# Weights quantised from sizes and signs made by ScalarE, the last unit summed in feature layout, and the first weight pack loaded from ScalarE's queue

## The chip, the cores and the metric

The kernel runs on the 8 cores of one Trainium2 chip. Each core works on its own two of the 16 sequences, and the cores exchange nothing. The time is that of the slowest core, in microseconds (us) on the device. Cores 0 to 3 lie on one die, cores 4 to 7 on the other.

A core has five engines, each with a queue of its own that is worked off in order: TensorE (PE, its weight loads shown as PEld), VectorE (DVE), ScalarE (ACT), GpSimd (POOL) and SyncE (SP), which here only issues transfers. Engines wait for each other through semaphores.

## The reference

Per sequence of 256 tokens with 128 features:

```python
xn = layernorm(x)
q, k, v = split(xn @ w_qkv.T + b_qkv)          # 16 heads of 8
q, k = rope(q), rope(k)
scores = where(causal, q @ k.T / sqrt(8), min)
ex = exp(scores - max(scores))
s = (ex / (sum(ex) + 1e-8)) @ v @ w_out.T + b_out

gamma = mean(abs(W))                            # one number for each of W1, W2
Wq = clip(round(W / (gamma + 1e-5)), -1, 1)     # each weight becomes -1, 0 or 1
h = relu(xn @ Wq1.T + b1)                       # 512 hidden features
g = silu(h @ Wq2.T + b2)
out = x + s * g
```

A weight rounds to 1 or -1 where its size is over half of gamma + 1e-5, else to 0.

## The kernel before, in words

A core holds its two sequences (batches 0 and 1) as four tiles of 128 tokens. x is normalised with tokens on partitions and transposed. Queries and keys are projected for all heads (the first batch by `project_first`, L341, the second in four pieces by `project_second`, L351, beside the first steps), turned by rope, and split in two half-precision parts that a matmul lays out by head (`stack`, L358 and L360); copies of the stacks go to SBUF (`qk_stack`), and DMAs from SP place them in `placed`. For the second batch the turning is done by GpSimd: `turn`, then `low`, the lower part, which waits for ScalarE's cast of the upper part (`high`, L955).

The main loop has 24 steps, six units for each of four groups (two batches, two halves of the heads). Each step holds, on TensorE, the first pass of a unit (L386, L387: scores with queries on partitions, into one of two banks of `scores_q`), and on VectorE its maximum (L793). After each group of six, VectorE splits the maxima into `mparts` (L800, L802), TensorE transposes them (L396), and VectorE and ScalarE copy them as a shift into `placed` (L822, L949). Eight steps behind, the second pass makes the same scores with keys on partitions (L439), ScalarE takes the exponential (L995), GpSimd zeroes what lies behind the diagonal (L1148), and TensorE weighs the values (`weigh`, L464).

The feed-forward part is laid into the steps by tables at the head of the file. The absolute sum of each weight matrix is taken by VectorE (`absolute`, L752), added over partitions by a matmul with ones (`gamma`, L597), and turned into thresholds (L757 to L761). The quantised weight is "w > t" minus "w < -t": `compare` (L769) makes `below`, `quantise` (L775 and L780) the rest. `hidden` (L565) is one of four matmul pairs, put in steps 4 to 7, each followed by a relu on ScalarE (`relu`, L971). `feed_forward` (L583, L585) comes in steps 16 to 19.

TensorE's clock is kept up by matmuls whose result nobody reads (`keep_warm`, L325): eight at the start, one more before and one after the first transposes of x, others at single steps.

The tail: the last group is weighed up to its last two-head units (`add_last_sums`, L477), copied to SBUF, turned to tokens by matmuls with the identity (L487), and the very last unit is added there, in token layout (`add_last_unit`, L496). Then come the division by the sums (L898, L900), the transposition to features (L539), the output projection (L544), the gate (L906) and the residual.

The order of work on each engine is the order in which the code stands; there is no planner.

## Time and profile before

| what | value |
|---|---|
| three runs | 63.15, 63.40, 63.44 us |
| the profiled execution's own time | 63.15 us |
| its span on the slowest core (core 0) | 61.4 us; the cores lie between 59.3 and 61.4 |
| busy share of the span | PE 87%, DVE 73%, ACT 55%, POOL 54% |
| chain that ended last, by engine | PE 60%, DVE 13%, DMA 9%, ACT 8% |

The span runs from the first to the last instruction on a core; the profiled execution's time has 1.75 us more around it. Part 2 of the profile page cuts the span of core 0 into 40 slices of 1.53 us and gives for each the busy share of an engine in tenths, and the granted TensorE clock in tenths of full speed:

```profile
PE   1999799889995699997995999999989999999520
DVE  2777708965999939879999998497789885476430
ACT  0910960879150064996996944377779288700400
PEclk9999999999999756999999999999999999999999
```

A busy TensorE is not one at full speed: its matmuls are pipelined and their ends are modelled. The chain of waits is followed back from the last instruction, at each step to what released it.

### The profile page before, as it was taken

What the parts mean: (1) busy time and instruction counts of PE and PEld (TensorE: products, weight loads), DVE (VectorE), ACT (ScalarE), POOL (GpSimd) and SP (SyncE); (2) the same over time, 40 slices, a digit from 0 to 9 for tenths busy, and PEclk for the clock granted to TensorE, in tenths of its full rate; (3) what the DMA queues carried; (4) which work ended last, traced back from release to release, by engine and by line L of the source; (5) the groups of instructions that cost most, each with busy time, mean ns of one, the idle gap of its engine ahead of it and who ended that gap; (6) DMA issues with size and microseconds to landing.
All of it is one profiled execution on the core that took longest, in us unless ns stands there. A gap on an engine that the chain in (4) does not pass through costs nothing.

```text
span 61.4 us, 1218 instructions; the slowest of 8 cores (59.3 to 61.4 us)
## 1 busy us (share of the span) xinstructions
PE 53.4 (87%) x438; PEld 32.9 (54%) x438; DVE 44.8 (73%) x101; ACT 33.6 (55%) x63; POOL 33.4 (54%) x72
## 2 busy tenths in 40 slices
PE   1999799889995699997995999999989999999520
PEld 0324377455341144685782567998564686759310
DVE  2777708965999939879999998497789885476430
ACT  0910960879150064996996944377779288700400
POOL 5887999219899948215379562422429267200020
PEclk9999999999999756999999999999999999999999
DMA  0695656700078000000059000000000000002002
GB/s 0 182 59 151 199 197 200 131 15 0 0 151 191 0 0 5 0 11 5 0 116 223 8 0 11 0 0 0 0 0 0 0 0 11 0 0 85 0 14 71
DMA packets 2556, 3.13 MB, mean 51 GB/s; under 512 B 349, under 2 KB 1526, under 8 KB 2550
## 3 DMA queue, kind: packets, MB, share of 16 engines
q1 hardware_dynamic: 2370, 2.96, 21.1%
q10 hardware_dynamic: 180, 0.10, 0.6%
q8 instruction: 3, 0.05, 0.3%
q14 instruction: 3, 0.02, 0.1%
HBM read 1.74 MB, written 0.26 MB: 33 GB/s over the span
## 4 chain that ended last, share of the span: by engine, by line
PE 60%; DVE 13%; DMA 9%; ACT 8%; issue 4%; SPq 1%; POOL 1%; POOLq 0%; DVEq 0%
PE scores_q L386 9%; PE pv L464 9%; DMA pack<-pack_in 9%; PE scores_k L439 7%; PE scores_q L341 6%; PE scores_q L387 6%; PE scores_k L565 4%; PE tail L585 3%; DVE mneg L793 3%; DVE below L769 2%; ACT hT L971 2%; DVE mparts L802 2%; ACT turned_hi L955 2%; ACT placed L949 2%; SPq L286 1%
## 5 line engine op out<-in xcount | busy, mean ns | idle before, releaser
L793 DVE TENSOR_REDUCE mneg<-scores_q 128x2 f32<-128x512 f32 (+1 forms) x24 | 16.3, 686 | 2.9 <-PE scores_q L387 2.5
L1148 POOL TENSOR_SCALAR_AFFINE_SELECT probs<-probs 128x256 f32<-128x256 f32 (+1 forms) x22 | 10.6, 485 | 11.7 <-ACT probs L995 11.3
L995 ACT ACTIVATE probs<-scores_k 128x512 f32<-128x512 f32 x22 | 12.7, 597 | 5.8 <-PE scores_k L439 5.2
L439 PE MATMUL scores_k<-placed 128*128 128x256 f16 (+1 forms) x58 | 8.1, 247 | 0.2 <-ACT probs L995 0.2
L387 PE MATMUL scores_q<-mask_bf,ident_bf 128*128 128x256 bf16 (+1 forms) x24 | 7.9, 327 | 0.0
L325 PE MATMUL pv<-warm 128*128 128x512 bf16 x11 | 5.2, 604 | 1.3 <-DVE warm L705 1.3
L464 PE MATMUL pv<-probs,vaug 128*32 128x256 f32 (+1 forms) x112 | 6.1, 332 | 0.0
L386 PE MATMUL scores_q<-qk_stack,placed 128*128 128x256 f16 (+1 forms) x40 | 6.1, 255 | 0.0
L439 PEld LDWEIGHTS scores_k<-placed 128*128 128x128 f16 x58 | 4.7, 98 | 2.0 <-issue 0.9
L971 ACT ACTIVATE hT<-scores_k,pack 128x512 f32<-128x512 f32 x4 | 2.7, 687 | 4.5 <-PE scores_k L565 4.5
L464 PEld LDWEIGHTS pv<-probs,vaug 128*32 128x32 f32 x112 | 3.1, 109 | 2.3 <-POOL probs L1148 0.7
L386 PE MATMUL scores_q<-qk_stack 32*128 32x256 f16 (+1 forms) x24 | 3.7, 258 | 0.6 <-DVE mneg L793 0.6
L1063 POOL MEMSET placed<- 128x512 f32 x8 | 3.9, 527 | 0.7 <-DVE xn L724 0.7
L822 DVE COPY placed<-misc 32x1024 f16<-32x1024 f16 x5 | 3.4, 687 | 0.9 <-PE misc L396 0.7
L386 PEld LDWEIGHTS scores_q<-qk_stack,placed 128*128 128x128 f16 x40 | 3.1, 102 | 1.8 <-issue 0.9
L341 PE MATMUL scores_q<-xnT,pack 128*128 128x256 f32 x8 | 3.6, 624 | 0.4 <-DMA pack<-pack_in 0.4
L1167 POOL TENSOR_TENSOR res<-sg,xs 128x128 f32<-128x128 f32 x1 | 0.5, 452 | 5.9 <-DVE sg L906 5.9
L949 ACT COPY placed<-misc 32x1024 f16<-32x1024 f16 x3 | 3.0, 1003 | 0.8 <-PE misc L396 0.8
L387 PEld LDWEIGHTS scores_q<-mask_bf,ident_bf 128*128 128x128 bf16 x24 | 2.4, 99 | 1.8 <-issue 1.5
L341 PEld LDWEIGHTS scores_q<-xnT,pack 128*128 128x128 f32 x8 | 2.5, 328 | 1.6 <-ACT xnT L939 1.1
L386 PEld LDWEIGHTS scores_q<-qk_stack 32*128 32x128 f16 x24 | 1.4, 98 | 3.4 <-DVE mneg L793 1.7
L325 PEld LDWEIGHTS pv<-warm 128*128 128x128 bf16 x11 | 1.4, 133 | 3.4 <-issue 2.1
(160 smaller groups left out, 116.1 us busy)
## 6 DMA issues: line engine op xcount, KB each, us to landing
placed<-qk_stack SPq DMA_DIRECT2D x8, 128.0 KB, 2.4
pack<-pack_in SPq DMA_DIRECT2D x2, 256.0 KB, 4.9
placed<-pattern_in SPq DMA_DIRECT2D x4, 128.0 KB, 2.9
pack<-pack_in SPq DMA_DIRECT2D x1, 258.0 KB, 5.2
xs<-x SPq DMA_DIRECT2D x2, 128.0 KB, 3.1
pack<-pack_in SPq DMA_DIRECT2D x1, 131.0 KB, 3.1
y<-res SPq DMA_DIRECT2D x1, 128.0 KB, 1.9
y<-res SPq DMA_DIRECT2D x1, 64.0 KB, 1.6
```

The costliest lines, as they stand in the source:

```text
L325: nc.tensor.matmul(bank, warm[:, 0:bank.shape[0]], warm[:, :], start=True, stop=True)
L341: mm = nc.tensor.matmul(first_bank[:, side, S * swapped:S * (swapped + 1)], wqk[:, 2 * side + swapped, :], xnT[:, 0, :], start=True, stop= ...
L386: nc.tensor.matmul(blocks[:, i, keys], q[:, g, queries], k[:, g, keys], start=i == 0, stop=False)
L387: nc.tensor.matmul(blocks[:, :, queries], ident_bf[:, :], mask_bf[:, :].unsqueeze(1).broadcast_to([P, heads, P]), start=False, stop=True). ...
L439: mm = nc.tensor.matmul(keys_bank(unit)[:, wide * i:wide * (i + 1)], k[:, g, keys], q[:, g, queries], start=i == 0 or not masked, stop=not ...
L464: mm = nc.tensor.matmul(bank[QUAD * g:QUAD * (g + 1), P * tile:S], values_of(T * b + tile, h, jp), p, start=tile == 0 and jp == 0, stop=ti ...
L793: nc.vector.tensor_reduce(dst, src, axis=AX_X, op=ALU.max, negate=True).then_inc(max_ready, 1)
L949: nc.scalar.copy(placed[other:other + QUAD, b, jp, m, :, :], misc[own:own + QUAD, :].bitcast(F16)[:, 0:S].unsqueeze(1).broadcast_to([QUAD, ...
L971: nc.scalar.activation(hT[:, f, :], hidden_bank(f), ACT.Relu, bias=b1[:, f:f + 1]).then_inc(h_by_act, 1)
L995: nc.scalar.activation(probs[:, n, u // 3, KINDS[u % 3], :], keys_bank(unit), ACT.Exp, scale=SCALE).then_inc(exp_ready, 1)
L1063: pool.memset(placed[:, b, jp, m, :, :].rearrange("p g s -> p (g s)").bitcast(F32), 0.0).then_inc(placed_cleared, 1)
L1148: nc.gpsimd.affine_select(out=view, in_=view, pattern=[[0, heads], [1, P]], compare_op=ALU.is_ge, fill=0.0, base=0, channel_multiplier=-1) ...
```

## The change

- **Sizes and signs.** ScalarE makes the size (`Abs`) and the sign of all weights, for the first matrix after the first two biases of step 0, for the second in steps 1 and 2. `quantise` is then one pass, (size > t) times sign, so `compare` and the threshold -t are gone, and the threshold is one instruction instead of three.
- **The second absolute sum** is the accumulated output of ScalarE's size pass, so VectorE's second `absolute` is gone. The second `gamma` and threshold move from steps 10 and 11 to step 4.
- **Quantising the first weights** moves from step 2 to step 1, and the four `hidden` pairs from steps 4 to 7 to steps 3 to 6.
- **The last unit** is added to the last sums with features on partitions, before the copy to SBUF; the step to tokens is then two plain transposes. `heads_to_tokens(2)` goes ahead of the last sums on TensorE, `normalise_heads(2)` ahead of the last copy on VectorE.
- **The first weight pack** (queries and keys) is issued from ScalarE's queue, behind the rope table, instead of from SP behind x.
- **Two warm-up matmuls** instead of one between the first transposes and the first projections.
- **GpSimd's `split_biases_rest`** goes behind the second `low`.

VectorE, from its copy of the first stack to the second half of the first six maxima (rows `mneg` are the maxima). Before:

```order
L765 CAST qk_stack<-scores_q 128x512
L793 TENSOR_REDUCE mneg<-scores_q 128x2 x2
L769 TENSOR_SCALAR below<-pack,thr 128x512
L793 TENSOR_REDUCE mneg<-scores_q 128x4
L775 SCALAR_TENSOR_TENSOR w1q<-pack,thr,below 128x512
L793 TENSOR_REDUCE mneg<-scores_q 128x2 x2
```

After:

```order
L751 CAST qk_stack<-scores_q 128x512
L773 TENSOR_REDUCE mneg<-scores_q 128x2 x2
L760 SCALAR_TENSOR_TENSOR w1q<-size,thr,sign 128x512
L773 TENSOR_REDUCE mneg<-scores_q 128x4
L773 TENSOR_REDUCE mneg<-scores_q 128x2 x2
L746 TENSOR_SCALAR thr<-misc 128x1
```

`below` is gone, and `w1q` stands behind the second maximum instead of the third.

ScalarE, from the biases of the second batch (`qk_biased`) to the copies of its stacks; `hT` are relus, `turned_hi` the casts that GpSimd's `low` waits for, `placed` the shift. Before:

```order
L985 ACTIVATE qk_biased<-pv,pack 128x256 x4
L971 ACTIVATE hT<-scores_k,pack 128x512
L955 CAST turned_hi<-turned 128x256
L971 ACTIVATE hT<-scores_k,pack 128x512 x2
L949 COPY placed<-misc 32x1024
L971 ACTIVATE hT<-scores_k,pack 128x512
L955 CAST turned_hi<-turned 128x256
```

After:

```order
L962 ACTIVATE qk_biased<-pv,pack 128x256 x2
L968 ACTIVATE size<-pack 128x512
L971 ACTIVATE sign<-pack 128x512
L962 ACTIVATE qk_biased<-pv,pack 128x256
L968 ACTIVATE size,wabs<-pack 128x512
L962 ACTIVATE qk_biased<-pv,pack 128x256
L971 ACTIVATE sign<-pack 128x512
L948 ACTIVATE hT<-scores_k,pack 128x512 x2
L932 CAST turned_hi<-turned 128x256
L948 ACTIVATE hT<-scores_k,pack 128x512 x2
L926 COPY placed<-misc 32x1024
L932 CAST turned_hi<-turned 128x256
```

Four passes are added between and behind the biases, and the last relu stands ahead of the shift copy instead of between it and the second cast.

TensorE's tail, from the last small weighing pieces. Before:

```order
L464 MATMUL pv<-probs,vaug 32x128 x4
L477 MATMUL pv<-probs,vaug 32x256 x4
L510 MATMUL tail<-ident,oT 128x128 x2
L534 MATMUL scores_q<-bias_parts,ones_bf 128x128 x2
L487 MATMUL scores_k<-ident,oT 128x128
L487 MATMUL pv<-ident,oT 128x128
L496 MATMUL pv<-vaug,probs 128x16 x4
```

After:

```order
L462 MATMUL pv<-probs,vaug 32x128 x4
L500 MATMUL tail<-ident,oT 128x128 x2
L476 MATMUL pv<-probs,vaug 32x256 x4
L481 MATMUL pv<-probs,vaug 32x128 x4
L524 MATMUL scores_q<-bias_parts,ones_bf 128x128 x2
L488 MATMUL scores_k<-ident,oT 128x128
L488 MATMUL pv<-ident,oT 128x128
```

The transposes of the third group (`tail`) come before the last sums, the last unit (of 128 columns, after the sums) before the transposes to tokens, which are one instruction each.

The core of the diff (declarations of tiles and semaphores left out):

```diff
--- before.py
+++ after.py
@@
 VALUES_COPY_STEP = 12
-HIDDEN_AT = {4: 0, 5: 1, 6: 2, 7: 3}
+HIDDEN_AT = {3: 0, 4: 1, 5: 2, 6: 3}
 HIGH_STEPS = (4, 7)
 STACK_STEP = 8
-ABS_STEP = 9
-GAMMA_STEP = 10
-BELOW_STEPS = (1, 13)
-QUANTISE_STEPS = (2, 14)
+GAMMA_STEP = 4
+QUANTISE_STEPS = (1, 14)
 FORWARD_AT = {16: 0, 17: 1, 18: 2, 19: 3}
...
@@
                 sp.dma_start(xs[:, T * b:T * (b + 1), :], tiles[b]).then_inc(x_loaded[b], 16)
-            sp.dma_start(packs[0][:], pack0_in).then_inc(pack_loaded[0], 16)
             sp.dma_start(packs[QUANT1][:], pack1_in).then_inc(pack_loaded[QUANT1], 16)
@@
                     pe.wait_ge(exp_ready, unit + 1)
-                for i in range(2):
-                    mm = nc.tensor.matmul(pv[QUAD * (2 * (u - 3) + i):QUAD * (2 * (u - 3) + i + 1), 1, 0:S],
-                                          values_of(T * b, head_of(3, 2 * (u - 3) + i), 1),
-                                          probs[:, n, 1, u - 3, S * i:S * (i + 1)], start=False, stop=True)
-                if u == 4:
+                if u < 5:
+                    for i in range(2):
+                        nc.tensor.matmul(pv[QUAD * (2 * (u - 3) + i):QUAD * (2 * (u - 3) + i + 1), 1, 0:S],
+                                         values_of(T * b, head_of(3, 2 * (u - 3) + i), 1),
+                                         probs[:, n, 1, u - 3, S * i:S * (i + 1)], start=False, stop=False)
+                else:
+                    for g in range(G):
+                        mm = nc.tensor.matmul(pv[QUAD * g:QUAD * (g + 1), 1, P:S], values_of(T * b + 1, head_of(3, g), 1),
+                                              probs[:, n, 1, 2, P * g:P * (g + 1)], start=False, stop=True)
                     mm.then_inc(pv_ps, 1)
-            def last_heads_to_tokens():
+            def last_heads_to_tokens(i):
                 pe.wait_ge(oT_ready, NG)
-                for i in range(T):
-                    mm = nc.tensor.matmul((second_bank[:, 0, 0:P], pv[:, 0, 0:P])[i], oT[:, NG - 1, P * i:P * (i + 1)], ident,
-                                          start=True, stop=i == 0)
-                    if i == 0:
-                        mm.then_inc(o_ps, 1)
-            def add_last_unit():
-                pe.wait_ge(exp_ready, LAST)
-                for g in range(G):
-                    mm = nc.tensor.matmul(pv[:, 0, SLOT * (2 * g + 1):SLOT * (2 * g + 2)],
-                                          probs[:, NG - 1, 1, 2, P * g:P * (g + 1)],
-                                          vaug[:, NT - 1, 2 * head_of(3, g) + 1, :], start=False, stop=g == G - 1)
-                mm.then_inc(o_ps, 1)
+                nc.tensor.transpose((second_bank[:, 0, 0:P], pv[:, 0, 0:P])[i], oT[:, NG - 1, P * i:P * (i + 1)], ident
+                                    ).then_inc(o_ps, 1)
@@
                     pe.wait_ge(ones_made, 1)
-                pe.wait_ge(abs_ready, n + 1)
-                if n == 1:
-                    pe.wait_ge(shift_by_dve, 1)
-                    pe.wait_ge(shift_by_act, 1)
+                    pe.wait_ge(abs_by_dve, 1)
+                else:
+                    pe.wait_ge(size_ready, 2)
                 nc.tensor.matmul(gamma_bank(n), ones[:, :], wabs[:, n:n + 1], start=True, stop=True).then_inc(gamma_ps, 1)
@@
             transpose_x(0)
-            keep_warm(1, spare)
+            keep_warm(2, spare)
             project_first(0)
@@
                 first_pass(step)
+                if step == GAMMA_STEP:
+                    gamma(1)
                 if step == LAST - 1:
@@
                             keep_warm(1, tail[:, :])
-                            pe.wait_ge(quant_step, 1)
-                        if n == 1:
-                            pe.wait_ge(quant_step, 4)
+                            pe.wait_ge(thr_ready, 2)
                         transpose_maxima(n)
@@
                     weigh(*WEIGH_AT[step])
-                if step == GAMMA_STEP:
-                    gamma(1)
                 if step in (STACK_STEP, STACK_STEP + 1):
@@
             weigh(3, 0)
+            heads_to_tokens(2)
             add_last_sums(3)
             add_last_sums(4)
-            heads_to_tokens(2)
+            add_last_sums(5)
             open_last_projection()
-            last_heads_to_tokens()
-            add_last_unit()
+            last_heads_to_tokens(0)
+            last_heads_to_tokens(1)
             last_to_features(0)
@@
-            def absolute(n):
-                dve.wait_ge(pack_loaded[(QUANT1, QUANT2)[n]], 16)
-                nc.vector.tensor_reduce(wabs[:, n:n + 1], (w1, w2)[n], axis=AX_X, op=ALU.add,
-                                        apply_absolute_value=True).then_inc(abs_ready, 1)
+            def absolute_first():
+                dve.wait_ge(pack_loaded[QUANT1], 16)
+                nc.vector.tensor_reduce(wabs[:, 0:1], w1, axis=AX_X, op=ALU.add,
+                                        apply_absolute_value=True).then_inc(abs_by_dve, 1)
+            def threshold(n):
-            def thresholds(n):
                 dve.wait_ge(gamma_ps, n + 1)
-                dve.tensor_scalar(gam[:, n:n + 1], gamma_bank(n), 1.0 / (F * D), Q_EPS, ALU.mult, ALU.add
-                                  ).then_inc(quant_step, 1)
-                dve.wait_ge(quant_step, 3 * n + 1)
-                dve.tensor_scalar(thr[:, 0, n:n + 1], gam[:, n:n + 1], 0.5, None, ALU.mult).then_inc(quant_step, 1)
-                dve.tensor_scalar(thr[:, 1, n:n + 1], gam[:, n:n + 1], -0.5, None, ALU.mult).then_inc(quant_step, 1)
+                dve.tensor_scalar(thr[:, n:n + 1], gamma_bank(n), 0.5 / (F * D), 0.5 * Q_EPS, ALU.mult, ALU.add
+                                  ).then_inc(thr_ready, 1)
@@
-            def compare(n):
-                dve.wait_ge(quant_step, 3 * n + 3)
-                dve.tensor_scalar(below[:, n, :], (w1, w2)[n], thr[:, 1, n:n + 1], None, ALU.is_lt).then_inc(below_ready, 1)
             def quantise(n):
-                dve.wait_ge(below_ready, n + 1)
-                if n == 0:
-                    nc.vector.scalar_tensor_tensor(w1q[:, :], w1, thr[:, 0, 0:1], below[:, 0, :], ALU.is_gt, ALU.subtract
-                                                   ).then_inc(weights_ready, 1)
-                else:
-                    for half, q in enumerate((w2q, w2q_wide)):
-                        part = slice(F // 2 * half, F // 2 * (half + 1))
-                        nc.vector.scalar_tensor_tensor(q[:, :], w2[:, part], thr[:, 0, 1:2], below[:, 1, part], ALU.is_gt,
-                                                       ALU.subtract).then_inc(weights_ready, 1)
+                dve.wait_ge(thr_ready, n + 1)
+                dve.wait_ge(size_ready, n + 1)
+                dve.wait_ge(sign_ready, n + 1)
+                parts = ((w1q, slice(0, F)),) if n == 0 else ((w2q, slice(0, F // 2)), (w2q_wide, slice(F // 2, F)))
+                for q, part in parts:
+                    nc.vector.scalar_tensor_tensor(q[:, :], size[:, n, part], thr[:, n:n + 1], sign[:, n, part],
+                                                   ALU.is_gt, ALU.mult).then_inc(weights_ready, 1)
@@
             low(1)
-            absolute(0)
-            thresholds(0)
+            absolute_first()
+            threshold(0)
             stack_copy(0, 1, first_bank[:, 1, :])
@@
                 maximum(step)
-                if step == GAMMA_STEP + 1:
-                    thresholds(1)
+                if step == GAMMA_STEP:
+                    threshold(1)
                 for n in range(NG):
@@
                         place_shift(n, 0)
-                if step == ABS_STEP:
-                    absolute(1)
                 if step in (STACK_STEP, STACK_STEP + 1):
                     stack_copy(1, step - STACK_STEP, pv[:, 1, :])
-                if step in BELOW_STEPS:
-                    compare(BELOW_STEPS.index(step))
                 if step in QUANTISE_STEPS:
@@
             gate(0)
-            weighted_copy(3)
             normalise_heads(2)
+            weighted_copy(3)
             normalise_last(0)
@@
             act.dma_start(rope_rows[:, :], rope_in).then_inc(rope_loaded, 16)
+            act.dma_start(packs[0][:], pack0_in).then_inc(pack_loaded[0], 16)
             act.wait_ge(eps_made, 1)
@@
+            def size_of(n):
+                act.wait_ge(pack_loaded[(QUANT1, QUANT2)[n]], 16)
+                total = dict(accum_out=wabs[:, 1:2]) if n == 1 else {}
+                nc.scalar.activation(size[:, n, :], (w1, w2)[n], ACT.Abs, **total).then_inc(size_ready, 1)
+            def sign_of(n):
+                nc.scalar.activation(sign[:, n, :], (w1, w2)[n], ACT.Sign).then_inc(sign_ready, 1)
             def high_h(f):
@@
                     bias_second_batch(1)
+                    size_of(0)
+                    sign_of(0)
                 if step in PROJECT_AT:
                     bias_second_batch(PROJECT_AT[step])
+                if step == 1:
+                    size_of(1)
+                if step == 2:
+                    sign_of(1)
                 if step in HIDDEN_AT:
@@
             low(0)
-            split_biases_rest()
             low(1)
+            split_biases_rest()
             for unit in range(MASKED_BY_PE):
```

## Rows read from the trace of the kernel before

**Rows 1.** All cores: span, mean granted clock of TensorE
```profile
core 0: 61.4 us, clock 0.972
...
core 7: 60.2 us, clock 0.972
```
**Rows 2.** Timeline, TensorE of core 0: start us, us, operation [idle before]
```profile
6.15 0.63 PE L325 MATMUL pv<-warm 128*128 128x512 bf16 x1
7.17 3.56 PE L341 MATMUL scores_q<-xnT,pack 128*128 128x256 f32 x8 [0.39 <-DMA pack<-pack_in]
```
**Rows 3.** Timeline, TensorE of core 5: its first projections
```profile
6.82 1.99 PE L341 MATMUL scores_q<-xnT,pack 128*128 128x256 f32 x8
```
**Rows 4.** Chain of waits, core 0, to 20 us: start us, us, what
```profile
1.80 5.23 DMA pack<-pack_in
...
17.16 1.47 DVE below L769
...
19.89 0.65 issue
```
**Rows 5.** Timeline, VectorE of core 0
```profile
19.15 1.29 DVE L775 SCALAR_TENSOR_TENSOR w1q<-pack,thr,below 128x512 f16<-128x512 f32 x1
...
35.07 0.48 DVE L769 TENSOR_SCALAR below<-pack,thr 128x512 f32<-128x512 f32 x1
```
**Rows 6.** Window of core 0: length; PE, PEld, DVE, ACT, POOL busy; clock; DMA
```profile
20.64:24.08 3.44, 3.44 (x13) 1.37 (x12) 2.39 (x5) 1.61 (x3) 2.42 (x4) 0.50 0.00 0
```
**Rows 7.** Timeline, ScalarE of core 0 at the start, with its DMA issue
```profile
0.82 0.64 ACTq L931 DMA_DIRECT2D rope_rows<-rope_in  x1
...
3.86 0.30 ACT L936 ACTIVATE std<-mv,eps 128x2 f32<-128x2 f32 x1 [0.87 <-DVE mv L719]
```
**Rows 8.** Part 6 of the page: DMA issues, KB each, us to landing
```profile
pack<-pack_in SPq DMA_DIRECT2D x2, 256.0 KB, 4.9
```
**Rows 9.** Chain of waits, core 0, from 26 to 33 us
```profile
26.33 0.69 ACT hT L971
...
30.05 0.12 PE misc L597 x2
...
32.01 1.10 DVE mparts L802
```
**Rows 10.** Timeline, ScalarE of core 0
```profile
14.75 0.84 ACT L985 ACTIVATE qk_biased<-pv,pack 128x256 f32<-128x256 f32 x2
...
21.59 0.69 ACT L971 ACTIVATE hT<-scores_k,pack 128x512 f32<-128x512 f32 x1 [3.13 <-PE scores_k L565]
...
30.36 0.61 ACT L990 CAST hT_hi<-hT 128x512 f16<-128x512 f32 x1
```
**Rows 11.** Timeline, TensorE of core 2: transposes of the first maxima
```profile
22.89 0.27 PE L396 MATMUL misc<-ident_h,mparts 128*64 128x128 f16 x2 [0.61 <-DVE mparts L802]
```
**Rows 12.** Timeline, core 0, all engines, from 28 to 38 us
```profile
28.88 0.58 ACT L963 CAST qk_stack<-pv 128x512 f16<-128x512 f32 x1 [0.59 <-PE pv L360]
...
31.92 1.16 POOL L1116 TENSOR_TENSOR hT_lo<-hT,hT_hi 128x512 f16<-128x512 f32 x1
...
33.56 1.00 ACT L949 COPY placed<-misc 32x1024 f16<-32x1024 f16 x1 [0.45 <-PE misc L396]
...
35.26 1.14 POOL L1148 TENSOR_SCALAR_AFFINE_SELECT probs<-probs 128x512 f32<-128x512 f32 x2 [0.70 <-ACT probs L995]
...
36.52 0.86 PE L464 MATMUL pv<-probs,vaug 128*32 128x256 f32 x16
```
**Rows 13.** Chain of waits, core 0, the tail
```profile
54.87 0.49 DVE oT L829
...
55.41 0.49 PE scores_k L487 x2
...
56.95 0.22 DVE linv L898
...
57.20 0.24 DVE onorm L900
```

17 lines of the change are left out of this document (9 added, 8 removed).

## The prediction

> **What bounds the kernel now.** I read the cores first. The time is that of the slowest core, and core 0 needs 61.4 us where core 7 needs 60.2 [rows 1]; the fastest, by the page, needs 59.3. Then I looked for the place where core 0 falls behind. It is early: the first projections of q and k, eight pieces on TensorE, take 3.56 us on core 0 and the same eight take 1.99 us on core 5 [rows 2, 3]. The ratio is close to two, so core 0 ran them at the 1.2 GHz level and core 5 at 2.4 GHz, although the granted-clock line of the page shows no dip there. What the engine did before: on both cores one warm-up matmul starts at 6.15 us; on core 5 the projections follow at 6.82, on core 0 only at 7.17, after TensorE had been idle for 0.39 us until the first weight pack landed.
>
> Then I read the chain of waits of core 0 [rows 4]. Its first long piece is that transfer, 5.23 us. Between 16 and 21 us VectorE is the bound: the comparison `below` stands on the chain with 1.47 us, and TensorE then stands 0.65 us ahead of the first hidden matmul ("issue" in the chain; the code waits there for `w1q`, which VectorE ends at 19.15 + 1.29 = 20.44 [rows 5]). From 20.64 to 24.08 TensorE is busy throughout and the granted clock is 0.50, the 1.2 GHz level [rows 6]. From 25 to 33 us the chain goes through ScalarE's relus, GpSimd and VectorE. From 33 to 45 us it is TensorE alone. The tail is a chain of short steps on VectorE and TensorE.
>
> **The sum, part by part.** The profiled execution took 63.15 us, 1.75 us more than its span; it is the lowest of the three runs, whose median of 63.4 lies 0.25 above.
>
> *Second warm-up matmul, and the first pack on ScalarE's queue.* The second warm-up fills the idle time before the projections. One takes 0.63 us [rows 2], so it ends by 7.41 at the latest, and since matmuls overlap more likely near 7.0; it delays nothing by more than 0.24 us, and I count nothing, its cover being the wait for the pack and for ScalarE's copy. What it can bring is the other clock level: core 0 differs from core 5 only in that gap. If core 0 runs the projections at 2.4 GHz it gains 1.57 us, and the slowest core is then core 7, so the kernel gains 61.4 - 60.2 = **1.2 us** (bounds 0 and 1.57). The pack itself: SP's issue of it starts at 1.80, ScalarE's queue is free at 0.82 + 0.64 = 1.46 [rows 7], so it is issued 0.34 us earlier. What ScalarE does behind it moves back by one such issue, 0.64, and has 0.87 us of idle time before the first standard deviation [rows 7] as cover. SP now issues the second pack in its place, beside it. If the two share the engines, the first lands as late as a pack issued second: 1.80 + 0.64 + 4.9 = 7.34 [rows 4, 7, 8] against 1.80 + 5.23 = 7.03 now. So the projections start between 0.35 us earlier (core 5's 6.82 has no wait for the pack) and 0.3 later; I take 0.
>
> The Trainium skill ("DMA: Bandwidth & Descriptors", section "Issuing engines are not separate DMA queues") says that transfers started from different engines run on the same DMA engines and interleave, so that a second issuing engine saves only issue time. By that rule the queue change brings at most the 0.34 us of issue and may cost the 0.3; no trace here has shown the two packs on two queues.
>
> *VectorE between 16 and 21 us.* `below` goes (1.47 us off the chain). `w1q` moves ahead of the third maximum and so onto the chain, at 1.29 us [rows 5]; TensorE's 0.65 us of waiting for it goes, because the first hidden matmul now stands one step earlier; the second gamma matmul comes in between, 0.12 us in its old place [rows 9]. Together -1.47 + 1.29 - 0.65 + 0.12 = **-0.7 us**. The price of `w1q` is open: a comparison over 512 columns cost 0.48 us at 35 us [rows 5] and 1.47 here [rows 4], so the term lies between -1.5 and -0.5. I keep 1.29, since GpSimd multiplies beside it in both places.
>
> The Trainium skill ("SBUF — State Buffer", "Who interferes with whom") states that a VectorE instruction with two SBUF inputs contends with a GpSimd instruction that reads SBUF, and that the loser blocks. By it the 1.29 us would stay in the new place; without it the term would be nearer -1.5.
>
> The values that `w1q` needs come from ScalarE. Its two biases end at 14.75 + 0.84 = 15.59; sizes and signs, each priced like a pass over 512 columns, 0.61 us [rows 10], end at 16.81, before the second maximum ends at 17.16. The cover is 0.35 us; each further 0.1 us of ScalarE would then cost 0.1. Sizes and signs of the second weights go into the 3.13 us in which ScalarE idles ahead of its first relu [rows 10]; queued behind them are the third and fourth bias, for which GpSimd still has work. The order of the built program shows the same two table loads as before.
>
> *The half-clock stretch.* It can cost at most half of 3.44 us, 1.72. On core 2, which has none, TensorE waits 0.61 us for VectorE at its end [rows 11], so only part of it is on the path. With 0.65 us less idling ahead of it the clock may stay up; I take **-0.3 us** (bounds 0 and -1.72).
>
> *From the first to the second transposes.* The last relu no longer stands between ScalarE's copy of the shifts and its copy that GpSimd waits for: 0.69 us off the chain [rows 9], and GpSimd's bias split is put behind that piece. VectorE loses the second absolute sum and two of three threshold steps ahead of the shift, and the shift, 1.10 us beside GpSimd's subtraction of 1.16 [rows 9, 12], may fall clear of it. But what is late next is ScalarE, which from its copies at 28.88 us on has just 0.45 us of idle time before the exponentials that follow the second shift copy [rows 12]. So the gain is 0.69 + 0.45, and what GpSimd's mask then leaves before TensorE's use of it: the first of two masks that start at 35.26 ends near 35.9, TensorE comes at 36.52, 0.6. Between 0.69 and 1.74; I take **-1.2 us**, the middle. The seven VectorE instructions that go are therefore mostly not gained here.
>
> *The tail.* Now: sums, VectorE's copy 0.49, from 55.41 to 56.95 two transposes by matmul and the last unit, then 0.22 + 0.24 to the second half: 2.57 us [rows 13]. After: two transposes 0.27 (as in rows 11), the last unit in feature layout 0.29 (4 of the 12 equal parts of 0.86 us that a weighing takes [rows 12]), the copy 0.49, transposes 0.27, two pairs of 0.46: 2.24, with 0.1 of handing over 2.34. So **-0.25 us** (0 to -0.6).
>
> Sum: -1.2 - 0.7 - 0.3 - 1.2 - 0.25 = -3.65, so 59.5 for the profiled execution, and **59.6 us** as a median.
>
> **Rivals.**
> (a) Some core still starts at 1.2 GHz, because its pack lands after the second warm-up. For: the pack is what core 0 waited for, and may land 0.3 later. Against: the gap would shrink from 0.39 to little. Loses the 1.2: 60.8 us.
> (b) The middle is given back: ScalarE's new passes and the half clock leave VectorE's savings unused. For: 0.45 us of idle time is little. Against: the relu that leaves the chain is on ScalarE itself. Loses 0.3 + 1.2: 61.1 us.
> (c) Slower: TensorE, now waiting more often for ScalarE, falls to 1.2 GHz between the second transposes and 45 us, where the chain is TensorE alone. Each such stretch costs 1.72 us [rows 6]. Without the clock terms the change gains 0.7 + 1.2 + 0.25 = 2.15, so one stretch gives 63.0 and from two on it is slower: 64.7 us. Against: that stage shows no idle time of that size.
> (d) The change doesn't do what it says: sizes and signs come late and `w1q` waits. It would take about 3 us on ScalarE, or a late third pack, to eat the gain: 63.4 us.
>
> **How the numbers follow.** Forecast 0.62, (a) 0.18, (b) 0.12, (c) 0.05, (d) 0.03. The forecast's own range is 58.1 to 60.3 (all bounds at once would go further); with (a) and (b), whose own terms are open by some 0.4 us, the range is 57.9 to 61.5, which leaves out (c), (d) and the ends. What can be told from no change is 0.5%, 0.3 us. Faster 0.92, same 0.03, slower 0.05.
>
> **What would show it.** The list of cores: no core over 60, or (a). The eight projections at about 2.0 us on every core. `w1q` behind the second maximum at 0.5 to 1.3 us, with no wait for ScalarE. No granted clock of 0.5 near 20 us. In the chain after the first transposes, ScalarE's copies and exponentials where relus and GpSimd stood. The tail from the sums to the last features 0.2 to 0.3 us shorter. I am wrong if the slowest core is one whose projections ran at 1.2 GHz, or if VectorE still sets the second transposes.

## The result, and the profile after

The changed kernel takes 60.85 us (median of 12 runs, 59.42 to 61.62) where the kernel before takes 63.35 (12 runs, 62.72 to 63.79): faster, with a ratio of 0.946, interval [0.940, 0.953]. That ratio, like those below, leaves out runs in which some cores were held back by a lower clock; the medians hold all runs, and by them it is 0.961. The forecast of 59.6 was 1.25 us too low: the time is inside the range and where rival (a) put it, at 60.8, though not by rival (a)'s cause.

The profiled execution took 60.92 us, 1.72 more than its span. The list of cores, which answers to [rows 1]:

```profile
core 0: 57.0 us, clock 0.990
...
core 2: 59.2 us, clock 0.970
...
core 4: 58.6 us, clock 0.971
...
core 6: 56.7 us, clock 0.991
core 7: 57.9 us, clock 1.000
```

Two cores stand apart, 2 and 4. The page is that of core 2; its rows of TensorE and of its granted clock (40 slices of 1.48 us) show where:

```profile
PE   1996539988989899899999999999989999995810
...
PEclk9999965799999999999999999999999999999999
```

The dip is at 7 to 12 us. The dip of the kernel before, at 20 to 24 us [rows 6], is gone on every core. A table by stage says it in numbers: each is the difference of the first starts in TensorE's timeline.

| stage, us | before, core 0 | before, core 2 | after, core 2 | after, all cores |
|---|---|---|---|---|
| first projections start | 7.17 | 7.54 | 8.36 | 6.95 to 8.36 |
| the eight projections | 3.56 | 1.97 | 3.40 | 1.95 to 1.99; 3.40 and 3.59 on cores 2 and 4 |
| first scores start | 15.00 | 14.06 | 16.03 | 13.49 to 16.03 |
| first scores to first transposes | 9.70 | 8.83 | 7.94 | 7.94 to 7.96 |
| first to second transposes | 8.55 | 8.25 | 7.01 | 7.01 |
| second to third transposes | 8.30 | 8.30 | 8.40 | 8.40 to 8.41 |
| third transposes to the end of the span | 19.85 | 19.86 | 19.82 | 19.80 to 19.98 |

So the middle gained 3.3 us against core 0, more than the 2.2 that was forecast; the tail gained next to nothing; and the start, which was to give 1.2, is 1.0 later on the slowest core. The sum is 61.4 + 1.03 - 1.76 - 1.54 + 0.10 - 0.03 = 59.2.

The start of core 2, from its chain of waits (start us, us, what), which answers to [rows 4]:

```profile
1.30 5.70 DMA xs<-x
...
7.02 0.49 DVE stats L704 x2
...
7.76 0.29 ACT std L913
8.05 0.27 ACT xnT L916
...
8.36 2.09 PE scores_q L339 x4
```

Where the first weight pack stood, x stands now. `xnT` L916 is the copy that the first projections need; ScalarE had to do the second batch's standard deviation ahead of it, and that batch landed at 7.00. TensorE's timeline on core 2, and behind it that of core 0, against [rows 2, 3]:

```profile
6.52 0.59 PE L323 MATMUL pv<-warm 128*128 128x512 bf16 x2
8.36 1.65 PE L339 MATMUL scores_q<-xnT,pack 128*128 128x256 f32 x3 [1.25 <-ACT xnT L916]
```

```profile
5.93 0.59 PE L323 MATMUL pv<-warm 128*128 128x512 bf16 x2
7.19 1.13 PE L339 MATMUL scores_q<-xnT,pack 128*128 128x256 f32 x4 [0.66 <-ACT xnT L916]
```

Two warm-ups in 0.59 us are at 2.4 GHz on both. On core 2 the clock fell in the 1.25 us behind them (its window of 8 to 12 us has a granted clock of 0.59); on core 0, with 0.66, it did not. Idle time alone does not decide: core 1 idled 1.62 us there and stayed at 2.4 GHz, core 4 idled 1.51 and fell.

In the kernel before, the slow cores lost time in another way. On core 0 the last warm-up took 0.63 us [rows 2], the duration at 1.2 GHz: the clock had not risen yet when TensorE idled for 0.39 us, and the projections ran at 1.2 GHz although the granted clock reads 1.00 there. The same holds for core 3, with 0.63 us and 0.26 us of idling. On core 2 the last warm-up took 0.38 us, so the clock had risen, and it stayed up through 1.39 us of idling:

```profile
5.78 0.38 PE L325 MATMUL pv<-warm 128*128 128x512 bf16 x1
7.54 1.97 PE L341 MATMUL scores_q<-xnT,pack 128*128 128x256 f32 x8 [1.39 <-DMA pack<-pack_in]
```

### The profile page after: what moved, and what is told of

Read it like the earlier page. It is cut to its first block, busy times and chain, and to the rows that moved or that the text cites. A ratio compares the mean times of both kernels' runs of the same rounds, so it can differ in the third digit from the quotient of the medians.

```text
span 59.2 us, 1213 instructions; the slowest of 8 cores (56.7 to 59.2 us)
## 1 busy us (share of the span) xinstructions
PE 50.6 (85%) x435; PEld 31.1 (53%) x437; DVE 41.4 (70%) x94; ACT 35.7 (60%) x68; POOL 33.5 (57%) x72
## 4 chain that ended last, share of the span: by engine, by line
PE 64%; DVE 15%; DMA 10%; ACT 3%; issue 3%; SPq 1%; DVEq 0%
PE scores_q L384 10%; DMA xs<-x 10%; PE pv L462 9%; PE scores_k L437 9%; PE scores_q L385 6%; PE scores_q L339 4%; PE tail L575 3%; DVE mneg L773 2%; PE scores_k L555 2%; PE tail L573 2%; PE tail L541 2%; DVE turn_a L722 1%; PE pv L358 1%; PE scores_q L534 1%; PE pv L356 1%
## 5 line engine op out<-in xcount | busy, mean ns | idle before, releaser
L913 ACT ACTIVATE std<-mv,eps 128x2 f32<-128x2 f32 x2 | 0.6, 295 | 4.1 <-DVE mv L707 4.1
```

## The experiments

Core executions are counted over all runs of a kernel, eight in each; those of the changed kernel have a median span of 57.4 us, and 17 of 96 lie more than 1 us above it, over 58.4. "Median core" is this median for a run's own kernel. The start of the changed kernel differs from run to run by more than most of the edits to the middle and the tail are worth, so those are judged by their stretches in the traces. Each edit is to the changed kernel, unless it says otherwise.

### The start: which transfer, which order, which warm-up

The theory: with the first pack on ScalarE's queue, x is late, and ScalarE's order passes that on. The rivals: the pack is what is late; or the second pack is; or the second warm-up is what decides.

**The first pack back on SP's queue.**

```diff
                 sp.dma_start(xs[:, T * b:T * (b + 1), :], tiles[b]).then_inc(x_loaded[b], 16)
+            sp.dma_start(packs[0][:], pack0_in).then_inc(pack_loaded[0], 16)
...
-            act.dma_start(packs[0][:], pack0_in).then_inc(pack_loaded[0], 16)
```

> The first pack goes back on SP's queue between x and the second pack, as in the kernel before; the second warm-up and all the rest stay. Theory (the queue move is what delayed x): first statistics on x at 3.1 to 3.7 us and those of the second batch at up to 5.8, as before, instead of 3.15 to 4.25 and up to 7.0; projections start at 6.8 to 7.5 and wait for the pack, not for ScalarE; the median span of a core falls by about 0.4 us, to 57.0. Rival: the queue move did start the pack earlier and pays; then the projections start 0.3 us later than in the changed kernel, at 7.8, and the time is 0.3 us longer.

59.30 us (58.84 to 60.43, 4 runs; ratio to before 0.932 [0.926, 0.937]). Median core 56.8, and 1 of 32 over 58.4. In the profile x lands early on all cores (first statistics at 3.16 to 3.66, the second batch's at 4.95 to 5.45 without a wait), the projections start at 6.34 to 7.27, and all eight cores take 1.94 to 1.99 us for them. Transfers of core 7 of the changed kernel (queue, KB each, us from issue to landing), then those of core 0 of this one:

```profile
pack<-pack_in ACTq DMA_DIRECT2D x1, 258.0 KB, 5.1
xs<-x SPq DMA_DIRECT2D x2, 128.0 KB, 4.2
```

```profile
pack<-pack_in SPq DMA_DIRECT2D x1, 258.0 KB, 4.4
xs<-x SPq DMA_DIRECT2D x2, 128.0 KB, 2.3
```

Over the cores x takes 3.6 to 4.6 us with the pack beside it and 2.3 to 3.2 ahead of it (2.4 to 3.6 in the kernel before). The queue move cost the changed kernel what the warm-up was to bring.

**The standard deviation of the second batch behind the first copy.**

```diff
                                      ).then_inc(std_ready, 1)
-            act.wait_ge(xnT_ps, 1)
-            nc.scalar.copy(xnT[:, 0, :], second_bank[:, 0, 0:S]).then_inc(xnT_ready, 1)
+                if b == 0:
+                    act.wait_ge(xnT_ps, 1)
+                    nc.scalar.copy(xnT[:, 0, :], second_bank[:, 0, 0:S]).then_inc(xnT_ready, 1)
```

> One line of order on ScalarE is changed: the standard deviation of the second batch stands behind the copy of the first transposed batch instead of ahead of it. Theory: in the changed kernel x lands later, since the first pack now runs beside it, and ScalarE, which works in order, holds the copy that the projections need until the second batch of x has landed. Then the projections, which started at 6.95 to 8.36 us (median of the cores 7.46), start at 6.5 to 7.6, at a warm-up's end or when the pack lands; the idle time ahead of them falls from 0.3 to 1.6 us to under 0.6; fewer cores take over 3 us for the eight projections (2 of 8 in the profile of the changed kernel), and the median span of a core falls from 57.4 by 0.3 to 0.9. Rival: the pack lands no earlier than the copy anyway (on core 1 the weight load waited for the pack last); then the starts stay within 0.2 of 7.46, the waits read 'DMA pack' instead of 'ACT xnT', and the time is the same within 0.5%.

60.05 us (59.12 to 60.73, 4 runs; ratio 0.940 [0.926, 0.953]); median core 57.1; 4 of 32 over 58.4. The wait for `xnT` is gone, and the projections start at 6.49 to 7.53 (median 7.32), where three cores wait for the pack. So ScalarE's order was worth 0.15 us, and the pack is next. It is no earlier on ScalarE's queue: issued at 1.5 us it takes 4.8 to 6.0 us in the changed kernel, issued at 1.8 on SP's queue 4.3 to 5.3. Theory and rival each hold in part. (Six cores lose 0.6 us later: 0.25 to 0.40 in a wait for the second batch's stacks, the rest behind the last residual, where only the output's transfer is left.) Three of eight cores ran the projections at the lower level. Core 4, TensorE:

```profile
4.79 0.60 PE L592 MATMUL tail<-rope_rows 24*128 24x512 bf16 x1
5.33 0.61 PE L323 MATMUL pv<-warm 128*128 128x512 bf16 x1
6.11 0.66 PE L330 MATMUL scores_k<-ident,xn 128*128 128x128 f32 x2 [0.18 <-DVE xn L712]
6.56 1.06 PE L323 MATMUL pv<-warm 128*128 128x512 bf16 x2
7.42 2.34 PE L339 MATMUL scores_q<-xnT,pack 128*128 128x256 f32 x5
```

This clock never rose before the projections: 0.60 us for the rope matmul is the 1.2 GHz duration, 0.39 the other. So there are two ways to lose here: the clock falls again behind the warm-ups (cores 2 and 4 of the changed kernel, core 3 here; granted clock 0.50), or it has not risen yet (cores 4 and 5 here, behind waits of 0.18 and 0.23 us for x; granted clock 1.00).

**The second pack held until x has landed.**

```diff
-            sp.dma_start(packs[QUANT1][:], pack1_in).then_inc(pack_loaded[QUANT1], 16)
             sp.wait_ge(x_loaded[1], 16)
+            sp.dma_start(packs[QUANT1][:], pack1_in).then_inc(pack_loaded[QUANT1], 16)
```

> The second pack is issued on SP's queue only after the second batch of x has landed (one line moved behind the wait that stands there), so x and the first pack share the DMA engines with nothing but the small rope rows. Theory: x is late because three transfers of 640 KB in all are under way at once; with the second pack out of the way x lands 0.4 to 0.8 us earlier, projections start at 6.6 to 7.2, and the median span of a core falls by 0.3 to 0.6 us; the second pack is then there at about 10 us, ahead of VectorE's absolute sum at 12. Rival: x is late because of the first pack alone, or because of the latency of a transfer and not of the bytes; then nothing changes at the start, or the absolute sum now waits and the first step of the scores comes later by up to 1 us.

60.22 us (59.35 to 60.79, 4 runs; ratio 0.941 [0.932, 0.950]); median core 57.5; 4 of 32 over 58.4. Projections start at 6.78 to 7.37, all eight cores take 1.99 us for them, and the waits for `xnT` are still up to 1.1 us. The second batch is earlier (statistics at 5.43 to 6.03 instead of 5.61 to 7.02): x takes 3.2 to 3.9 us, between the 3.6 to 4.6 of the changed kernel and the 2.3 to 3.2 with the first pack behind it. So the second pack has a part in the delay of x, the smaller one by this one profile. The time hardly shows it, as six cores lose 0.5 to 0.8 us behind the second transposes.

**One warm-up, as before.**

```diff
-            keep_warm(2, spare)
+            keep_warm(1, spare)
```

> The second warm-up matmul ahead of the first projections is taken out again; the queue move stays. Theory: one more warm-up covers only 0.2 us of an idle time that is now 0.3 to 1.6 us, so it decides little: the share of core executions with a slow start (a span more than 1 us above the median of 57.4; about one in five) rises a little at most, the start itself stays at 7.46 within 0.1, and the time changes by under 0.5%. Rival (the prediction's term): the warm-up holds TensorE's clock at 2.4 GHz; without it most cores take over 3 us for the projections and the slowest core is 1.5 us longer in every run.

61.02 us (60.04 to 61.42, 5 runs; ratio on record 0.968 [0.961, 0.975]); median core 57.5, and 14 of 40 over 58.4, against 17 of 96 with two. Two cores of the profile took 3.30 and 3.71 us for the projections, not most of them, so the rival falls. The theory does not hold either: the share of slow starts doubles. The ratio on record is 2% above that of two warm-ups, the medians only 0.3% (61.02 and 60.85), and the two shortest runs, 60.04 and 60.48, are 0.95 of the kernel before. With x late the second warm-up is worth something, and these runs do not settle how much.

**The kernel before, with the second warm-up alone.**

```diff
             transpose_x(0)
-            keep_warm(1, spare)
+            keep_warm(2, spare)
```

> The kernel before with one edit: a second warm-up matmul ahead of the first projections, the first pack still on SP's queue. Theory (the prediction's first term without the queue move): a core runs the projections at 1.2 GHz when TensorE stands idle ahead of them, about one core execution in five before, so nearly every execution has one such core; the second warm-up closes the gap, core executions with a span over 61 us become rare (one in thirty, as with the changed kernel's pack back on SP's queue), and the time falls by 0.8 to 1.4 us. Rival: the pack lands behind the second warm-up on some core anyway; then the time is the same within 0.5%.

62.03 us (61.45 to 62.84, 10 runs) against 63.29 (61.41 to 64.13, 18 runs). In 12 of those 18 runs at least one core has a span over 61 us, 20 of 144 core executions; with the second warm-up 1 of 80 (61.1). In the profile all eight cores take 1.96 to 2.04 us for the projections. The ratio on record, between runs without such a core, is 1.003 [0.996, 1.009]: there nothing differs. The medians fall by 1.26 us: the first term of the sum, without the queue. That the long cores of the other runs are cores with slow projections, like cores 0 and 3 in the profile of the kernel before, no trace shows; that the second warm-up removes them, these counts do.

### The middle: who gave the 3.3 us

**The first weights quantised on VectorE again.**

```diff
+                if n == 0:
+                    dve.wait_ge(neg_ready, 1)
+                    dve.tensor_scalar(below[:, :], w1, thr_neg[:, 0:1], None, ALU.is_lt).then_inc(below_ready, 1)
+                    maximum(2)
+                    dve.wait_ge(below_ready, 1)
+                    nc.vector.scalar_tensor_tensor(w1q[:, :], w1, thr[:, 0:1], below[:, :], ALU.is_gt, ALU.subtract
+                                                   ).then_inc(weights_ready, 1)
+                    return
```

> The first weights are quantised on VectorE as in the kernel before: a negative threshold, the comparison for below behind the second maximum, and w1 greater than the threshold minus below behind the third; ScalarE still writes sizes and signs, and the hidden blocks keep their new steps. Theory: between the first scores and the first hidden matmul the time follows the VectorE instructions that stand on the chain; in the changed kernel it is 3.99 to 4.01 us on every core, and with the comparison (1.47 us) back it is 5.4 to 5.7 us, every span 1.4 to 1.7 us longer. Rival (the prediction's -0.7 for this stretch): w1q in its new place had cost nearly as much as the comparison, so undoing it costs only 0.5 to 0.9 us.

64.50 us (62.87 to 64.70, 4 runs), with a median above that of the kernel before, run beside it (63.35; 61.96 to 63.89). First scores to first hidden matmul: 5.53 to 5.55 us on every core, against 4.00: the theory's 1.5. It cost more than that, because on six of eight cores the half clock came back: 5.2 to 6.7 us from there to the first transposes instead of 3.9. TensorE ahead of the first hidden matmul on core 2, and then the windows of that core (length; busy time of PE, PEld, DVE, ACT, POOL; granted clock; DMA):

```profile
18.78 0.59 PE L559 MATMUL scores_k<-xnT_hi,w1q 128*128 128x512 f16 x1 [1.85 <-issue]
```

```profile
18.00:22.00 4.00, 3.22 (x13) 1.17 (x13) 2.04 (x4) 0.90 (x2) 1.99 (x3) 0.56 0.00 0
22.00:26.00 4.00, 4.00 (x17) 1.63 (x16) 1.94 (x5) 2.22 (x5) 0.67 (x1) 0.58 0.01 2
```

In the changed kernel that wait is 0.30 us, and the granted clock of core 0 stays up, against [rows 6]:

```profile
20.00:24.00 4.00, 3.76 (x30) 2.27 (x29) 3.73 (x7) 3.40 (x7) 1.55 (x3) 1.00 0.01 2
```

So the half clock at 20 us goes with TensorE's waiting there: it came on six of eight cores behind 1.85 us, on seven of eight behind the 0.65 of the kernel before, and on none behind 0.30. A wait for `w1q` is not needed for it, as the run with the hidden blocks a step later shows.

What VectorE does instead, in the changed kernel on core 0: `w1q` starts 0.44 us behind the end of ScalarE's sign, and takes 1.81 us.

```profile
14.73 0.64 ACT L971 ACTIVATE sign<-pack 128x512 f16<-128x512 f32 x1
15.81 1.81 DVE L760 SCALAR_TENSOR_TENSOR w1q<-size,thr,sign 128x512 f16<-128x512 f32 x1
```

**The second absolute sum on VectorE again.**

```diff
-GAMMA_STEP = 4
+GAMMA_STEP = 10
...
-                if step == GAMMA_STEP:
+                if step == GAMMA_STEP + 1:
                     threshold(1)
...
+                if step == 9:
+                    absolute(1)
...
-                nc.scalar.activation(size[:, n, :], (w1, w2)[n], ACT.Abs, **total).then_inc(size_ready, 1)
+                nc.scalar.activation(size[:, n, :], (w1, w2)[n], ACT.Abs).then_inc(size_ready, 1)
```

> The absolute sum of the second weights goes back to VectorE behind the tenth maximum, its gamma matmul and threshold to the steps they had before; ScalarE's size pass of them stays, without its sum. Theory: between the first and second transposes the changed kernel gained by VectorE's relief (7.01 us on every core, against 8.3 to 8.8 before), so one 0.59 us instruction, the threshold behind it and a shift that again falls beside GpSimd's subtraction bring back 0.6 to 1.5 us of it. Rival (the prediction's step: VectorE's instructions go mostly ungained, ScalarE's relu was the piece): the stretch stays within 0.2 us of 7.01.

61.91 us (60.13 to 61.93, 4 runs). From the first to the second transposes 7.93 us on every core instead of 7.01, while 0.25 comes back in the stretches beside it: 0.66 net, and the theory holds. The run prices the sum together with the later place of its `gamma` and threshold, which move with it. The chain of core 0 between the transposes is VectorE again:

```profile
25.77 0.59 DVE wabs L745
26.36 0.60 DVE qk_stack L756
26.95 1.20 DVE mneg L778 x2
28.15 0.07 DVE thr L751
28.21 0.40 DVE mparts L785
...
28.64 1.10 DVE mparts L787
...
29.88 0.27 PE misc L394 x2
```

In the changed kernel (core 0) the last 1.1 us that lead to them are TensorE's alone, against [rows 9]:

```profile
27.64 0.22 PE scores_k L437 x2
27.86 0.89 PE tail L541 x8
28.75 0.23 PE misc L394 x2
```

**The hidden blocks a step later again.**

```diff
-HIDDEN_AT = {3: 0, 4: 1, 5: 2, 6: 3}
+HIDDEN_AT = {4: 0, 5: 1, 6: 2, 7: 3}
```

> The four hidden blocks and their relus go back to steps 4 to 7; all the rest of the changed kernel stays. Theory: this only moves work of TensorE across the first transposes: the stretch from the first scores to the first transposes falls from 7.94 us by 0.3 to 0.7 (one block of 0.45 to 0.63 us, and the 0.30 us wait for w1q), the stretch to the second transposes rises from 7.01 by 0.4 to 0.7, and the sum of both stays within 0.3 us. Rival (the prediction's 0.69 for the last relu between ScalarE's copies): the second stretch rises by 0.7 or more and the first falls by less than 0.2, so the span is 0.5 us or more longer.

62.09 us (61.38 to 63.03, 5 runs). On seven cores first scores to first transposes 8.01 us (7.95), to the second 7.37 (7.01): 0.42 longer, between theory and rival. On core 1 the half clock came back, for another 1.6 us. TensorE did not wait for `w1q` there; it had waited for VectorE's third maximum, as long as on the seven cores that stayed at 2.4 GHz (0.85 to 0.86 us):

```profile
18.52 0.39 PE L384 MATMUL scores_q<-qk_stack 32*128 32x256 f16 x2 [0.85 <-DVE mneg L773]
19.10 0.53 PE L555 MATMUL scores_k<-xnT_hi,w1q 128*128 128x512 f16 x1
```

**GpSimd's bias split ahead of its last subtraction again.**

```diff
-            low(1)
             split_biases_rest()
+            low(1)
```

> GpSimd splits the rest of the biases ahead of its last subtraction for the second batch again, as in the kernel before; all the rest of the changed kernel stays. Theory: the stretch between the first and second transposes gained 1.5 us, of which VectorE's absolute sum gave 0.92 and the earlier hidden blocks 0.36; the remaining 0.2 to 0.3 is GpSimd's order, so the stretch rises from 7.01 to 7.2 or 7.3. Rival: GpSimd has slack there, and the stretch stays within 0.1 us.

60.27 us (60.23 to 61.83, 4 runs). The ratio on record, 0.977 [0.972, 0.982], is to runs of the kernel before of 61.41 to 61.91 us and cannot be set beside the 0.946. The median is below the changed kernel's, so the runs do not show the loss; the trace does. Neither theory nor rival: the stretch between the transposes stays at 7.01, but the one ahead of it is 0.42 us longer on every core. VectorE's second half of the shift on core 0, in the changed kernel and here, then what GpSimd does beside it here:

```profile
21.35 0.18 DVE L782 SCALAR_TENSOR_TENSOR mparts<-mparts,mneg 128x16 f16<-128x16 f16 x1
```

```profile
21.21 0.59 DVE L782 SCALAR_TENSOR_TENSOR mparts<-mparts,mneg 128x16 f16<-128x16 f16 x1
```

```profile
21.11 0.66 POOL L1096 TENSOR_TENSOR bias_second<-bias_first,bias_middle 1x256 f32<-1x256 f32 x1
```

An instruction on 16 columns takes 0.18 us alone, and as long as GpSimd's subtraction lasts where that has begun. By the rule of the Trainium skill ("SBUF — State Buffer", "Who interferes with whom"), that VectorE instructions with two SBUF inputs contend with a GpSimd instruction that reads SBUF, this is to be expected; the trace agrees, with 0.41 us for the pair.

The four single undoings, 1.5, 0.66, 0.42 and 0.42, make 3.0 without the half clock, more than core 2 gained at full clock (45.24 - 43.17 = 2.07 from the first scores to the end). An explanation would be that two of them stand on one path, so that undoing either costs the whole; no run took two back at once. The times of runs agree with the 2.07: the four shortest of the changed kernel (59.42 to 60.14) lie 1.9 us below the five shortest of the kernel before that ran beside the last experiments (61.41 to 61.91).

### The tail

**The last unit in token layout again**, with the old order of the third normalisation.

```diff
-            heads_to_tokens(2)
             add_last_sums(3)
             add_last_sums(4)
-            add_last_sums(5)
+            heads_to_tokens(2)
             open_last_projection()
-            last_heads_to_tokens(0)
-            last_heads_to_tokens(1)
+            last_heads_to_tokens()
+            add_last_unit()
```

> The last unit is weighed in token layout behind the last transposes, and VectorE's third normalisation stands behind the last copy, as in the kernel before. Theory: the tail gained nothing: what the sums' copy to the normalised heads lost (2.57 us before, 1.39 after) came back as the transposes of the third group ahead of the sums and the last unit inside them (0.72) and a longer pair of output projections (0.36), so from the third transposes to the end it stays at 19.8 to 20.0 us, and the time within 0.2 us. Rival (the prediction's -0.25): 0.25 us longer, 20.1 to 20.2.

61.41 us (60.75 to 62.23, 4 runs); from the third transposes to the end 19.82 to 19.93 us on the eight cores, against 19.80 to 19.98. The theory holds: the new tail gained next to nothing. To the end of the last residual, without the output's transfer, it is 17.76 to 17.78 us in the changed kernel and 17.85 to 17.86 here: 0.09 us. The changed kernel's tail on core 0, against [rows 13]:

```profile
49.91 0.37 PE tail L500 x2
50.27 0.57 PE pv L476 x8
50.84 0.26 PE pv L481 x8
...
51.13 0.49 DVE oT L809
...
51.67 0.34 PE scores_k L488
...
52.03 0.22 DVE linv L874
...
52.28 0.24 DVE onorm L876
...
53.34 0.87 PE scores_q L534 x4
```

The first line is the third group's transposes, which lay behind the sums before and now delay them.

**Two versions put together.** The pack on SP's queue, and `heads_to_tokens(2)` behind the last sums with `normalise_heads(2)` behind the last copy; the second version holds the second pack too.

```diff
-            heads_to_tokens(2)
             add_last_sums(3)
             add_last_sums(4)
             add_last_sums(5)
+            heads_to_tokens(2)
...
-            normalise_heads(2)
             weighted_copy(3)
+            normalise_heads(2)
```

> Two edits to the changed kernel: the first pack back on SP's queue behind x, and the third group's transposes behind the last sums again, with VectorE's third normalisation behind the last copy. Theory: the transposes (0.37 us) then lie beside VectorE's copy, and the third normalisation (0.46 us) beside the transposes of the last heads (0.34), so 0.2 to 0.3 us of the tail goes: 19.6 us from the third transposes to the end instead of 19.85, and about 59.0 us against the 59.3 of the pack on SP's queue alone. Rival: VectorE's third normalisation now stands ahead of the last one and costs what the transposes gave; then 19.85 and 59.3.

> As the version with the pack on SP's queue and the third group's transposes behind the last sums, and the second pack is issued only once the second batch of x has landed. Theory: the first pack then has the DMA engines to itself behind x and lands earlier, so the projections that waited for it (two of eight cores, 0.4 and 0.9 us) start with the warm-up's end, at 6.3 to 6.9, and the time falls by another 0.2 to 0.4 us. Rival: the pack's landing is its issue plus a latency that the second pack does not lengthen; the same within 0.5%, or slower where the absolute sum waits for the second pack.

58.24 us (57.98 to 58.77, 6 runs) and 58.27 (58.06 to 58.72, 6 runs), against 63.29 for the kernel before beside them, so 8% by the medians; the ratios on record, to the same runs of before of 61.41 to 61.91 us, are 0.947 [0.939, 0.954] and 0.945 [0.940, 0.950]. Every run of both is below the shortest of the changed kernel, 59.42, and of the kernel before. No core execution of 96 lies more than 1 us above the median core, 56.2. The tail is 19.3 to 19.7 us instead of 19.8 to 20.0, and to the end of the last residual 17.26 to 17.27 instead of 17.77: 0.5 us, more than the 0.2 to 0.3 of the theory, since the sums take 0.43 instead of 0.57 us as well; the rival falls. Holding the second pack brings nothing here, against its theory: the first pack takes 3.8 to 4.9 us instead of 4.0 to 5.3.

## Why the prediction was right, and where it was not

The sign of the change and the range held; the likeliest case did not. One of the prediction's two signs of being wrong came true: on the slowest core the projections ran at 1.2 GHz. That the time lies in the range is in part luck, as the start came 2.2 us worse than the sum had it and the middle 1.1 better.

- **Second warm-up and the queue, -1.2.** This is the step that failed. The warm-up by itself is worth 1.26 us of the medians, though not only by filling idle time: core 2 of the kernel before kept 2.4 GHz through 1.39 us of it, and cores 0 and 3 had not reached that level yet. The queue move took the gain back: I weighed when the pack would land (0.35 earlier to 0.3 later) and not what it would do to x, which it now runs beside; x takes 3.6 to 4.6 us, where it takes 2.3 to 3.2 with the pack behind it on SP's queue, and ScalarE's order carries the second batch's delay into the first batch's copy. Rival (a) has the right time, by luck, and the wrong transfer. The rule of the Trainium skill that I cited ("DMA: Bandwidth & Descriptors", "Issuing engines are not separate DMA queues"), that transfers of different engines interleave, speaks of x as much as of the two packs; I applied it only to the packs.
- **VectorE between 16 and 21 us, -0.7.** At full clock the stretch lost 8.83 - 7.94 = 0.89. Up to the first hidden matmul it lost 1.55 (5.54 to 3.99), and 0.66 came back from there to the transposes (3.29 to 3.95). Two parts were off and nearly cancel: `w1q` takes 1.81 us, beyond the 0.5 to 1.3 that I gave, and the third maximum (0.60) no longer stands ahead of it. Of TensorE's 0.65 us of waiting, which I took to go, 0.30 stay. Sizes and signs were in time, as forecast: 0.64 us each, the first sign ended at 15.37, and `w1q` began at 15.81, right behind the second maximum.
- **The half-clock stretch, -0.3.** Right in kind, too small: core 0 took 18.25 us from the first scores to the second transposes and core 2, without half clock, 17.08, so 1.17. I took the wait at the stretch's end for slack that would swallow most of it.
- **First to second transposes, -1.2.** Core 2 gained 1.24, but not by my reason. "The seven VectorE instructions that go are therefore mostly not gained" is wrong: the second absolute sum with its `gamma` and threshold is worth 0.92 in this stretch. ScalarE is not next; TensorE is. GpSimd's new order, which I booked here, gives 0.42 in the stretch ahead. The relus' earlier step is worth 0.36 here where I had 0.69.
- **The tail, -0.25.** It measured -0.09. From the copy to the normalised heads it lost 1.18 us (2.57 to 1.39). Ahead of the copy 0.72 came in: `heads_to_tokens(2)` with 0.37 where I had 0.27, the last unit with 0.26 where I had 0.29, and sums that are 0.09 longer. So this part gave 0.46, more than I had, chiefly because one pair of division and normalising stands on the chain where I counted two. What I left out is the second output projection, now on the chain behind ScalarE's second copy: 0.87 for both pairs where 0.50 stood.
- The rivals (b), (c) and (d) did not come: no half clock from 12 us on, no wait for sizes or signs.
- The terms add up to -3.65, which from the median of 63.4 gives 59.75, not 59.6; the slip is small beside the misses above.

## What to carry to other kernels

A transfer moved to a second queue starts beside what stood ahead of it on the first: ask which of the two is needed first, and what the engine that waits for the later one does in order ahead of the work that the earlier one released. When a wait at TensorE goes, look for a half-clock stretch behind it; here it was worth more than the wait (1.17 us on core 0, where TensorE's waits of 0.59 and 0.65 us became one of 0.30). A granted clock of 1.00 does not show that the clock has risen; compare the durations of the same matmul. And for a sum over a tail, list every instruction that the new order puts ahead of the step that sets the end, not only those that are new, and count once what stands on the chain once.

## What the runs showed of the hardware that was not expected

- The 1.2 GHz level came back after TensorE's waits in the middle of a kernel that is otherwise busy: on six of eight cores behind a wait of 1.85 us that all eight had, on one of eight behind a wait of 0.85 that all eight had, on none behind 0.30.
- The same kernel, on cores that do the same work, had the clock fall behind 1.25 and 1.51 us of idling and stay up behind 1.62.
- Eight projections took 3.56 us on a core whose granted clock reads 1.00 there, and 1.99 on another: a clock that has not risen yet at the start of the kernel is not in that line (cores 0 and 5 of the kernel before).
- VectorE's pass of (size > t) times sign over 512 columns takes 1.81 us, where the pass with the comparison result took 1.29, each beside GpSimd's multiplications. On the second matrix, in pieces of 256 columns, the shorter piece takes 0.47 us with either, so how much of the 0.52 is the pass itself and how much its meeting with GpSimd is not shown.
- Holding back a third transfer of 256 KB, with the first pack behind x on SP's queue, left the time where it was (58.27 against 58.24 us).
